# Graph attention on one core: the row factor v spread over the partitions by DMA instead of by TensorE

## What was changed

- The parts of `v`, the bfloat16 transposes and the twelve broadcast matmuls a batch go. `v` stays float32, is transposed by four float32 transposes, copied to a tile of 12x512, stored to DRAM, and loaded back with two rows at a time broadcast to all partitions (512 KB), into three slots.
- ScalarE copies the adjacency of a batch from uint8 to float32 into the four PSUM banks that become free; `adj_in` has one buffer.
- Edge tiles read `v` from SBUF and the adjacency from PSUM.
- In pairs 3 and 4 the reciprocal and quotients stand two tiles later in VectorE's order.
- `copy_vT` and the sums of squares stand elsewhere in ScalarE's order; in the first batch `gate_low` and one `head_products`, `head_sums` stand before the first pair.
- The last batch's columns are finished in three parts (192, 128, 64), more of the first part on GpSimd; its gates use both banks by turns.

```diff
-                    if c == 0:
-                        dve.wait_ge(S["vb_ready"], H * b + h + 1)
+                    if j == 0 and k == 0:
+                        dve.wait_ge(S["adj_done"], C * b + c + 1)
+                    if i == 0:
+                        dve.wait_ge(ld_v[j % VSLOTS], 16 * (2 * b + j // VSLOTS + 1))
                     dve.wait_ge(S["ew_free"], 4 * H * b + 2 * C * j + i + 1)
-                    ve.scalar_tensor_tensor(out=ew[:, (2 * C * j + i) % SLOTS, :], in0=VB[h % 4][:], scalar=u[:, q, c, h:h + 1],
-                                            in1=adj_in[:, q, c, :], op0=ALU.max, op1=ALU.mult).then_inc(S["ew_ready"], 1)
+                    ve.scalar_tensor_tensor(out=ew[:, (2 * C * j + i) % SLOTS, :], in0=v_all[:, j % VSLOTS, k], scalar=u[:, q, c, h:h + 1],
+                                            in1=ADJ[c][:], op0=ALU.max, op1=ALU.mult).then_inc(S["ew_ready"], 1)
...
-                    ve.tensor_tensor(v_rest, v, v_parts[:, :, 0:H], ALU.subtract).then_inc(S["scores"], 1)
...
-                    ve.tensor_copy(v_parts[:, :, H:2 * H], v_rest).then_inc(S["scores"], 1)
...
-                    ve.tensor_tensor(v_parts[:, :, 2 * H:3 * H], v_rest, v_parts[:, :, H:2 * H],
-                                     ALU.subtract).then_inc(S["scores"], 1)
...
+            def store_v(b, q):
+                sp.wait_ge(S["vT_done"], b + 1)
+                sp.dma_start(v_rows[q], v_T[:]).then_inc(S["st_v"], 16)
+
+            def load_v(b, q, j):
+                rows = v_rows[q, 2 * j:2 * j + 2, :].rearrange("(o k) n -> o k n", o=1)
+                sp.dma_start(v_all[:, j % VSLOTS], rows.broadcast_to([P, 2, N])).then_inc(ld_v[j % VSLOTS], 16)
...
+                for j in range(VSLOTS, HP):
+                    sp.wait_ge(S["ew_ready"], 4 * H * b + 2 * C * (j - 2))
+                    load_v(b, q, j)
...
+                if not last:
+                    store_v(b + 1, 1 - q)
+                    sp.wait_ge(S["st_v"], 16 * b + 32)
+                    for j in range(VSLOTS):
+                        if j:
+                            sp.wait_ge(S["ew_ready"], 4 * H * b + 2 * C * (j + 4))
+                        load_v(b + 1, 1 - q, j)
...
+            def adjacency(b, c):
+                act.wait_ge(S["ld_adj"], 16 * b + 16)
+                if not isinstance(b, int) or b:
+                    act.wait_ge(S["ew_ready"], 4 * H * b - 2 * C + 2 * c + 2)
+                a.activation(ADJ[c][:], adj_in[:, c], ACT.Copy).then_inc(S["adj_done"], 1)
...
                 copy_out(b, 3)
+                if not last:
+                    copy_vT(b + 1, 1 - q)
                 gates(b, 3)
...
                 copy_out(b, 4)
-                if not last:
-                    copy_vT(b + 1, 1 - q)
-                if not first:
-                    row_squares(b - 1)
+                for c in range(C):
+                    adjacency(b + 1, c)
+                    if c and not first:
+                        row_squares(b - 1, (0, 0, 2, 3)[c], (0, 2, 3, C)[c])
                 copy_out(b, 5)
...
-                        between |= {i + 5: between.get(i + 5, []) + [f] for i, f in enumerate(attended(b, q, j - 1))}
+                        at = 7 if j in (3, 4) else 5
+                        between |= {i + at: between.get(i + at, []) + [f] for i, f in enumerate(attended(b, q, j - 1))}
...
-            def broadcast_v(b, q, h):
-
-                if h == 0:
-                    pe.wait_ge(S["vT_done"], b + 1)
-
-                if h > 3 or not isinstance(b, int) or b:
-                    pe.wait_ge(S["ew_ready"], 4 * H * b + 2 * C * (h // 2 - 2) + 2 * C - 1 + h % 2)
-                te.matmul(VB[h % 4][:], head_sel[:, h], v_T[:, q], start=True, stop=True).then_inc(S["vb_ready"], 1)
...
-                broadcast_v(b, q, 10)
+                if not last:
+                    transpose_v(b + 1)
                 gates(b, q, 3, last)
                 transpose_out(b, 3)
-                broadcast_v(b, q, 11)
                 attend(b, q, 4)
 
-                if not last:
-                    transpose_v(b + 1)
                 means(b, q)
                 transpose_out(b, 4)
-                if not last:
-                    broadcast_v(b + 1, 1 - q, 0)
-                    broadcast_v(b + 1, 1 - q, 1)
                 attend(b, q, 5)
```

More of the change, by code:

```diff
@@ L38, in gat_layernorm @@
     SLOTS = 16
-    SETUP = 19
+    SETUP = 13
     DVE_SETUP = 12
     WARM = 12
-    NPART = 3
+    VSLOTS = 3
     assert N == 512 and H * E == D and B % 2 == 0
@@ L60, in gat_layernorm @@
         x_in = sb("x_in", [P, C, D])
[L61 removed]
+        adj_in = sb("adj_in", [P, C, N], U8)
         w_hi = sb("w_hi", [P, KD, 2 * D], F32R)
@@ L96, in gat_layernorm @@
         s_pos = sb("s_pos", [P, C, H])
-        v_parts = sb("v_parts", [P, C, P], BF16)
-        v_T = sb("v_T", [P, 2, N], BF16)
+        v = sb("v", [P, C, H])
+        zeros = sb("zeros", [P, P], BF16)
+        v_T = sb("v_T", [H, N])
+        v_all = sb("v_all", [P, VSLOTS, 2, N])
         u = sb("u", [P, 2, C, H])
@@ L128, in gat_layernorm @@
         y_last = ex
+        w_in = ew[:, 0:3, :].rearrange("p s n -> p (s n)")[:, 0:KD * D].rearrange("p (k n) -> p k n", k=KD)
+        w_gate_in = gate[:, 0:KD]
         gate_bias_hi = y[:, 0]
         gate_bias_off = y[:, 1]
+        gate_bias_in = y[:, 2]
         HG = [pb("hg0"), pb("hg1")]
-        VB = [pb("vb0"), pb("vb1"), pb("vb2"), pb("vb3")]
+        ADJ = [pb("adj0"), pb("adj1"), pb("adj2"), pb("adj3")]
         OUT = pb("out_T")
@@ L136, in gat_layernorm @@
         G_BANK = [HG[0], HG[1], HG[1], HG[1]]
+        G_BANK_LAST = [HG[0], HG[1], HG[0], HG[1]]
         d_max_T = HG[0][:, P:2 * P]
         d_max = HG[0][:, 2 * P:2 * P + H]
[L139 to L140 removed]
         mean_ps = HG[1][:, 0:D]
[L142 to L145 removed]
+        vtp = HG[0][0:H, :]
+        names = """st_last ld_w ld_wg ld_cols ld_rows ld_hb ld_xT ld_x ld_adj st_y st_v ld_v0 ld_v1 ld_v2
+            pool_setup dve_setup adj_done gate_bias_split gate_bias_done
             w_hi_done w_lo_done xhi_done xlo_done h_done th_done thw_done thh_done sd_done hcopy_done g_done gate_done hb_done hb_sum_done hm_done
             scores mxT_done mxb_done exps_done vtp_done vT_done vals_done
[L148 to L149 removed]
+            ew_ready ew_free outT_copied tr_done inv_done att_done
+            alone_done att1_done x_forms_done gate1_done elu_exp_done elu_done mixed moments sums_done mean_done squares_done var_done rstd_done y_done ld_x_last mean_last_done rest_last_done att_last_done exp_last_done elu_last_done y_early_done att_late_done elu_late_done y_late_done stats_done last_y_done""".split()
         S = {n: sem(n) for n in names}
[L151 to L154, removed]
+        ld_v = [S["ld_v0"], S["ld_v1"], S["ld_v2"]]
+        NSC = 4
+        NEX = 4
+        EARLY = slice(0, 3 * VW)
+        MIDDLE = slice(3 * VW, 5 * VW)
+        FINAL = slice(5 * VW, D)
+        LATE = slice(3 * VW, D)
         def feature_bank(b, c):
@@ L204, in step @@
             def step(b, q, first, last, ahead=True):
-                if not first and not last:
-                    sp.wait_ge(S["alone_done"], b + 1)
+                if not last:
+                    sp.wait_ge(S["adj_done"], C * b + C)
                 if ahead:
@@ L249, in before @@
                 g.memset(eps[:], EPS / 4).then_inc(S["pool_setup"], 1)
[L250 to L258, removed]
+                pool.wait_ge(S["pool_setup"], 10)
+                g.affine_select(out=ident[:], in_=ident[:], compare_op=ALU.not_equal, fill=1.0, base=0,
+                                pattern=[[-1, P]], channel_multiplier=1).then_inc(S["pool_setup"], 1)
                 g.memset(vals[:, 1], 0.0).then_inc(S["pool_setup"], 1)
@@ L345, in scale, with step_last @@
                 g.tensor_tensor(shift[:], neg_mean[:], rstd[:], ALU.mult).then_inc(S["rstd_done"], 1)
+            def step_last(b, q):
+                subtract_x(b - 1)
+                mix(b - 1)
+                pool.wait_ge(S["gate1_done"], B)
+                pool.wait_ge(S["x_forms_done"], B)
+                g.tensor_tensor(rest_last[:], gate[:], x_plus1[:], ALU.mult).then_inc(S["rest_last_done"], 1)
+                mean(b - 1)
+                pool.wait_ge(S["att_done"], HP * b + 3)
+                pool.wait_ge(S["mean_last_done"], C)
+                g.tensor_tensor(att[:, q, :, EARLY], att[:, q, :, EARLY], mean_last[:, :, EARLY],
+                                ALU.add).then_inc(S["att_last_done"], 1)
+                pool.wait_ge(S["rest_last_done"], 1)
+                g.tensor_tensor(rest_last[:], x_last, rest_last[:], ALU.subtract).then_inc(S["rest_last_done"], 1)
+                y = y_last[:, :, EARLY]
+                pool.wait_ge(S["exp_last_done"], 3)
+                g.tensor_tensor(y, y, above_last[:, :, EARLY], ALU.add).then_inc(S["elu_last_done"], 1)
+                pool.wait_ge(S["elu_last_done"], 1)
```

(161 more changed lines are left out.)

110 lines of the change are left out of this document (35 added, 75 removed).

## What the kernel has to compute

```python
h = einsum('bnd,ade->bane', feat_in, W)
th = tanh(h)
attn = (th @ w_src) + swapaxes(th @ w_dst, 2, 3)
attn = where(attn >= 0, attn, 0.2 * attn)
attn = softmax(where(~adj, -999.0, attn), axis=-1)
feat_out = elu(einsum('banm,bame->bane', attn, h) + b)      # heads side by side
gate = sigmoid(feat_in @ H_w.T + H_b)
x = layernorm(x + gate * feat_out + (1 - gate) * feat_in)
```

## Baseline

| | |
|---|---|
| time, median of 3 (lowest, highest) | 731.41 us (729.68, 731.73) |
| profiled execution | 729.9 us, span 728.1 us |
| busy: TensorE, VectorE, GpSimd, ScalarE | 692.6, 684.2, 598.1, 384.9 us |
| chain that ended last | PE 75%, DVE 15%, issue 5%, ACT 2% |
| of it by line | `attend` 39%, `products` 26%, edge tiles 8%, `broadcast_v` 4% |
| granted TensorE clock | 0.99 of 2.4 GHz |
| DMA | 43.82 MB, 60 GB/s; 768 KB lands in about 4.5 us, 256 KB in 4.9 us |

### Its profile

The page is one execution under the profiler, slowest core; times in us unless marked ns, Lnnn a source line. Parts: engine busy times, 40 slices in busy tenths (PEclk is TensorE's granted clock), DMA queues, the critical chain, the costliest instruction groups (busy, mean ns, idle before and its releaser), DMA issues.

```text
span 728.1 us, 12760 instructions
## 1 busy us (share of the span) xinstructions
PE 692.6 (95%) x3473; PEld 396.3 (54%) x3530; DVE 684.2 (94%) x1277; ACT 384.9 (53%) x811; POOL 598.1 (82%) x438
## 2 busy tenths in 40 slices
PE   8899999999999999999999999999999999999980
PEld 5555656555555565646556465655555565564430
DVE  7899999999999999999999999999999999999985
ACT  6423456373655637366472745647365563736372
POOL 3875897979989798898979889797988979796461
PEclk9999999999999999999999999999999999999995
DMA  6110112111121211113121121211113131102102
GB/s 188 53 51 1 58 45 102 45 44 58 45 101 43 101 43 43 58 43 101 43 82 50 48 65 43 101 43 48 57 40 101 43 101 43 44 15 93 38 1 86
DMA packets 32875, 43.82 MB, mean 60 GB/s; under 512 B 1234, under 2 KB 26580, under 8 KB 32852
## 3 DMA queue, kind: packets, MB, share of 16 engines
q1 hardware_dynamic: 24660, 31.35, 13.7%
q10 hardware_dynamic: 8192, 12.19, 4.7%
HBM read 30.95 MB, written 12.58 MB: 60 GB/s over the span
## 4 chain that ended last, share of the span: by engine, by line
PE 75%; DVE 15%; issue 5%; ACT 2%; POOL 1%; DMA 1%; DVEq 1%; ACTq 0%; SPq 0%; POOLq 0%
PE out_T L969 39%; PE hg L882 26%; DVE ew L723 8%; PE tr L977 4%; PE vb L953 4%; PE hg L938 1%; DVE sd L672 1%; DVE ex L758 1%; ACT h_sb L445 1%; DVE att L741 1%; DMA xT_in<-in_xT 1%; PE hg L943 1%; DVE th_w L657 0%; POOL x_plus L384 0%; PE hg L915 0%
## 5 line engine op out<-in xcount | busy, mean ns | idle before, releaser
L723 DVE SCALAR_TENSOR_TENSOR ew<-vb,u,adj_in 128x512 f32<-128x512 f32 x768 | 532.6, 736 | 1.7 <-PE vb L953 1.7
L969 PE MATMUL out_T<-ew,vals 128*64 128x512 f32 x1536 | 358.9, 600 | 2.1 <-DVE ew L723 0.8
L969 PEld LDWEIGHTS out_T<-ew,vals 128*64 128x64 f32 x1536 | 109.7, 136 | 193.2 <-issue 163.2
L284 POOL TENSOR_TENSOR th_w<-th,score_w 128x768 f32<-128x768 f32 x58 | 107.4, 1852 | 64.5 <-ACT th L441 54.3
L474 ACT ACTIVATE att_T<-out_T,tiny 128x512 f32<-128x512 f32 x96 | 66.1, 688 | 135.7 <-PE out_T L969 135.3
L882 PE MATMUL hg<-w_hi,xT_hi 128*128 128x384 f32 x384 | 107.8, 389 | 9.5 <-ACT h_sb L445 6.6
L882 PE MATMUL hg<-w_lo,xT_hi 128*128 128x384 f32 x384 | 87.8, 336 | 0.0
L882 PE MATMUL hg<-w_hi,xT_lo 128*128 128x384 f32 x384 | 87.4, 335 | 0.0
L288 POOL TENSOR_TENSOR th_w<-th_w 128x384 f32<-128x384 f32 x58 | 78.1, 1347 | 4.6
L451 ACT ACTIVATE gate_tanh<-hg 128x384 f32<-128x384 f32 x64 | 31.3, 490 | 92.2 <-PE hg L882 92.2
L882 PEld LDWEIGHTS hg<-w_hi,xT_hi 128*128 128x128 f32 x384 | 68.9, 191 | 19.8 <-issue 14.4
(11 more groups left out here) (120 smaller groups left out, 804.0 us busy)
## 6 DMA issues: line engine op xcount, KB each, us to landing
xT_in<-in_xT SPq DMA_DIRECT2D x16, 768.0 KB, 4.6
x_in<-in_x SPq DMA_DIRECT2D x15, 768.0 KB, 4.5
out<-y ACTq DMA_DIRECT2D x15, 768.0 KB, 3.5
adj_in<-in_adjT SPq DMA_DIRECT2D x16, 256.0 KB, 4.9
xT_in<-in_x SPq DMA_DIRECT2D x1, 768.0 KB, 6.4
ew<-in_W SPq DMA_DIRECT2D x1, 576.0 KB, 4.1
scratch<-in_HwT SPq DMA_DIRECT2D x1, 576.0 KB, 7.9
score_w<-in_w_rows SPq DMA_DIRECT2D x1, 384.0 KB, 7.0
```

Of the source, the lines that this page charges most:

```text
L284: g.tensor_tensor(th_w[:, c % 2], th[:, c].unsqueeze(1).broadcast_to([P, 2, D]), score_w[:], ALU.mult).then_inc(S["thw_done"], 1)
L723: ve.scalar_tensor_tensor(out=ew[:, (2 * C * j + i) % SLOTS, :], in0=VB[h % 4][:], scalar=u[:, q, c, h:h + 1], in1=adj_in[:, q, c, :], op0 ...
L969: te.matmul(OUT[VW * k:VW * k + VW, :], vals[:, q, c, h, :], ew[:, t % SLOTS, :], start=(c == 0), stop=(c == C - 1)).then_inc(S["ew_free"], 1)
```

## Measured

Faster: a run takes 2.5% less time than it did.

| | before | after |
|---|---|---|
| time, median of 4 | 730.57 us (729.68 to 731.73) | 712.28 us (711.58 to 713.25) |
| ratio, 95% interval | | 0.9753 [0.9736, 0.977] |
| span of the profiled execution | 728.1 us | 709.8 us |
| first product starts | 22.58 us | 28.41 us |
| last product ends | 709.03 us | 694.69 us |

The kernel is 18.3 us faster. The two spans differ by the same 18.3 us, which splits into 5.8 us more before the first product, 20.2 us less between first and last product, and 4.0 us less behind the last one.

The account below looks back on a forecast made before the run. TensorE was taken as the tighter engine before and VectorE as the bound after, at 42.0 us a batch, 1.1 us less over 15 batches: 731.4 - 17 + 3 (start) - 3 (end) = 714 us, range 703 to 729.

Parts of the forecast that it names:

- The main cause: Steady batch: TensorE, busy 42.72 of 43.12 us, is tighter than VectorE at 41.45 us; the change takes twelve broadcast matmuls from it.
- The price of the broadcasts: TensorE, steady batch: time freed by removing twelve broadcast matmuls, at least 1.8 us and at most 4.4 us a batch.
- the chain's share: Lower limit of TensorE's freed time: the broadcasts' 4% of the chain of waits, at least 1.8 us a batch.
- the records' length: Upper limit of TensorE's freed time: 13.2 us for 36 recorded broadcasts, 0.37 us each, at most 4.4 us a batch.
- TensorE falls below VectorE, which then bounds the period: Steady batch after the change: VectorE's work of about 41.1 us plus 0.9 us of waits sets a 42.0 us period.
- the 0.9 us of remaining waits: VectorE, steady batch: waits left after the change, added to about 41.1 us of work for 42.0 us.
- VectorE's three missing conversions: VectorE, steady batch: three small conversions go, 0.8 us in four batches each, 0.6 us a batch in all.
- The strongest rival: Products reading a float32 SBUF row beside GpSimd and transfers: 40 ns slower, 768 times, 31 us, 745 us; slower given 0.13.
- The start: Before the first product: two transfers in a row cost about 6 us more, 3 us of them used for later work.
- The end: End stage: VectorE no longer waits 3.7 us for GpSimd, 3 us less.
- Broadcasting by DMA: Steady batch: broadcasts add 3 MB a batch but have more than ten microseconds each to land.

## Review

### Why the prediction came out right, and which steps of it did not hold

The prediction was 714 us, from a steady period of 42.0 us, a start 3 us longer and an end 3 us shorter. Measured were 712.28 us, from 730.57 us before, with a steady period of 42.0 us.

**The main cause: TensorE's queue set the pace before, and the broadcast matmuls took room in it.** This step held. The old kernel with twelve other matmuls a batch left out (the low part of x in the gates' projection) and its broadcasts kept took 713.0 us, as little as the changed one. With filler matmuls put into the changed kernel (twelve a batch, 2.6 us of TensorE's queue) the period rose from 42.0 to 43.9 us and the time to 739.8 us. That is above the kernel before, and the fillers also took more of the queue than the broadcasts had (about 1.8 us, below). The old kernel with VectorE relieved of 1.43 us a batch fell by only 0.3 us a batch.

**The price of the broadcasts was the least that the forecast allowed.** It put it at 1.8 to 4.4 us a batch, from the chain's share and from the records' length. The stretches of TensorE's queue between one pair's accumulation and the next, read from start to start in its timeline, add up to about 21.2 us a batch before and 19.5 us after. That is 1.7 us less, although the float32 transposes of v now take 0.13 us more (0.36 instead of 0.23 us). So the twelve broadcasts took about 1.8 us, 0.15 us each. Their records of 0.38 us overlap the work behind them and are not a price.

**"TensorE falls below VectorE, which then bounds the period" did not hold.** The two came out level. TensorE's own queue after the change is an estimate of 41.0 us: 19.5 us of stretches, in which 0.4 us are a wait for ScalarE, and six accumulations of 3.58 us from start to start. VectorE is busy 41.1 us. The period is 42.0 us because each also waits for the other: VectorE 0.9 us a batch for transposes, and TensorE 0.9 us in the accumulation of pair 1 (4.58 us instead of 3.65), while VectorE joins the two branches of the elu, one long operation between two tiles. Pairs are counted from 0. With VectorE relieved of 1.43 us a batch, that accumulation took 3.65 us again and the period fell by 0.9 us, to 41.1 us, TensorE's own queue. The rest of the relief turned into waits of VectorE, 1.4 us a batch instead of 0.9. The chain of waits, too, still runs 72% through TensorE after the change, where it was 75%.

**The step that had no ground is the 0.9 us of remaining waits, and that it came true was luck.** The forecast set this number without a row and left the later quotients out of the sum. They carry half of the gain: with the quotients of pairs 3 and 4 back in their old place the changed kernel took 721.4 us, 9.1 us more, with 1.5 us of waits a batch instead of 0.9. The same move alone in the old kernel gave 1.8 us, since there TensorE's queue set the pace: the wait of 1.34 us in pair 3 came back as one of 0.88 us in pair 5 and as 0.3 us more in the next batch's first pair. So 43.1 us became 42.6 us by the shorter queue, the lighter VectorE and the other moves together, and 42.0 us by asking later. What VectorE's three missing conversions (0.6 us of busy time a batch, overlapping their neighbours) and ScalarE's new order gave was not measured apart.

**The early quotients are not costly everywhere.** The old kernel without the twelve gate matmuls kept them and still came to a period of 41.9 us, with 0.5 us of waits a batch. The changed kernel differs in that the transposes of v now stand ahead of the gates and of the transposes that pair 4's quotients need, and with early quotients it waits 0.6 us there, where the old kernel did not wait. Whether that is the reason was not tested.

**The products did not get slower.** The strongest rival was that a float32 row read from SBUF beside GpSimd and the transfers would cost each product 40 ns, 31 us in all. A product took 731 ns against 736, although the DMA share had risen from 0.18 to 0.41. This fits what the Trainium skill says in "SBUF — State Buffer", section "Who interferes with whom": "A DVE instruction with at most one SBUF input, outside the 2-port perf modes, does not contend with GpSimd". The product still has one input tile in SBUF and one in PSUM; they only changed places. The same page of the Trainium skill, section "SBUF: two separate sides", says that the engines' ports and those of the DMA are separate. The trace agrees: no large group of VectorE in the steady stretch grew by more than 1% with the traffic (the 384-column operation took 609 ns against 607), except the elu's joining operation, which has another cause (last section).

**The start.** The forecast was 6 us more before the first product, of which 3 us are used. The first product starts 5.8 us later (28.41 against 22.58 us), and in that gap VectorE does 3.8 us of work that stood later (the low part of the gate weights, 1.73 us, one product with the score weights, 1.08 us, one sum, 0.95 us). From first to last product the kernel takes 20.2 us less, 3.4 us more than the 16.8 us of fifteen periods, which is about this work.

**The end.** The forecast was 3 us less; it is 4.0 us, from the last product to the end of the span 15.1 instead of 19.1 us. VectorE no longer sits 3.7 us waiting for GpSimd's first part of the elu. The end stage was not varied by itself, so this rests on the two timelines.

**Broadcasting by DMA was free in the steady stretch.** A load of 512 KB landed in 3.8 us, the median of 96, and VectorE waited for such a load once, 0.5 us, before the first batch. The stores of the result land later than before (5.3 instead of 3.5 us), and no idle time of an engine is put down to them.

### What to carry to other kernels

When two engines are both busy for 96% or more of a period, take or add a known amount of work on each, one at a time: in the kernel before, twelve matmuls of 0.17 us a batch were worth 17 us on TensorE, and 1.4 us a batch on VectorE only 7 us, although their busy shares differed by 3% of the period. Take the price of a matmul from the start of the work behind it, not from its record (0.38 us recorded, 0.15 to 0.22 us in the queue). After the relief, look for what each engine waits for in the other, and weigh each reordering together with the relief: moving the quotients gave 2 us alone and 9 us with it. Moving a row to all partitions by DMA costs a store and a load once (7.2 us at the start), and nothing that showed in the steady stretch, where the loads have three slots and are asked for two pairs ahead (about 14 us, a third of the period).

### What the runs showed of the hardware that was not expected

One VectorE operation became longer: the elu's joining operation on 128x1536, with both inputs in SBUF. It takes 1.75 us where it finishes the last batch but one, while GpSimd is waiting for it. In the steady stretch it took 2.08 us before and 2.29 us after. The timelines of GpSimd and VectorE around it in the kernel after:

```profile
247.32 1.84 POOL L301 TENSOR_TENSOR th_w<-th,score_w 128x768 f32<-128x768 f32 x1 [1.32 <-ACT th L458]
249.24 2.40 POOL L305 TENSOR_TENSOR th_w<-th_w 128x384 f32<-128x384 f32 x1
```

```profile
248.49 2.29 DVE L778 SCALAR_TENSOR_TENSOR ex<-ex,att 128x1536 f32<-128x1536 f32 x1
```

GpSimd's first operation ends at 249.16 us, and the elu ends 1.62 us later, about its undisturbed length. GpSimd's second one ends 0.86 us after the elu; it takes 1.01 us elsewhere and 2.40 us here. The same in the kernel before:

```profile
249.29 1.86 POOL L284 TENSOR_TENSOR th_w<-th,score_w 128x768 f32<-128x768 f32 x1 [1.69 <-ACT th L441]
251.22 2.40 POOL L288 TENSOR_TENSOR th_w<-th_w 128x384 f32<-128x384 f32 x1
```

```profile
250.69 2.08 DVE L758 SCALAR_TENSOR_TENSOR ex<-ex,att 128x1536 f32<-128x1536 f32 x1
```

Here the elu ends at 252.77 us, again 1.62 us after GpSimd's operation (251.15 us). So the two do not share time: each waits for the other to end, the wait stands in the record as a longer duration, and it depends on where the operations meet. "SBUF — State Buffer" of the Trainium skill, section "SBUF: two separate sides", calls this an exclusive lock, held for the whole instruction, and the trace agrees.

The changed kernel with the elu done on 32 columns shows both halves apart:

```profile
242.66 1.84 POOL L301 TENSOR_TENSOR th_w<-th,score_w 128x768 f32<-128x768 f32 x1 [1.69 <-ACT th L458]
244.57 1.01 POOL L305 TENSOR_TENSOR th_w<-th_w 128x384 f32<-128x384 f32 x1
```

```profile
243.95 0.59 DVE L778 SCALAR_TENSOR_TENSOR ex<-ex,att 128x32 f32<-128x32 f32 x1
```

The short elu takes 0.18 us undisturbed and 0.59 us here, and it ends 0.04 us after GpSimd's first operation. GpSimd's second one then takes its usual 1.01 us. So leaving the columns out relieved VectorE of less than the elu's recorded length, 1.43 us of busy time a batch and not 2.1 or 2.3 us, and it relieved GpSimd of 1.4 us as well.
